# A graph network on one core: the second edge order beside the first's scatters, and a radial stage with its steps further ahead

## The diff under test

In the ordering stage the first chunk of places has 64 columns and the others 392 (before 404 each). The record number within the block has a buffer for each order (`number`, `number2`), and the step that writes it into the loaded records (`set_local`) is spread between the chunks of both orders, where it stood as one loop between the two orders. In the radial stage the records are loaded into a tile of their own, four macros ahead, and ScalarE copies the columns that TensorE turns; the weights have two buffers in PSUM and the turned features one; the gathers, turns, weights and inner layer run a macro further ahead, the inner layer stands before the sums, and the fold is a macro later. The store of the turned features is issued by ScalarE, and the second order's records are loaded for two macros at a time.

```diff
     T, NBK, M = e.T, e.NT, e.M
-    chunks = [(a, min(T, a + 404)) for a in range(0, T, 404)]
-    wide = chunks[0][1]
     PIECE, BUFS = min(T, 64), 3
+    wide = 392
+    chunks = [(0, PIECE)] + [(a, min(T, a + wide)) for a in range(PIECE, T, wide)]
     pieces = [(a, min(T, a + PIECE)) for a in range(0, T, PIECE)]
...
         dummy, dummy2 = sb("dummy", [P, fill, REC]), sb("dummy2", [P, fill, REC2])
-        number, block_of, ones = sb("number", [P, T], I32), sb("block", [P, T]), sb("ones", [P, T])
+        number, number2 = sb("number", [P, T], I32), sb("number2", [P, T], I32)
+        block_of, ones = sb("block", [P, T]), sb("ones", [P, T])
         junk = sb("junk", [P, 2, T])
...
                 b = k % BUFS
-                pool.wait_ge(places, (z - 1) // wide + 1)
+                pool.wait_ge(places, 1 + sum(c[0] < z for c in chunks[1:]))
                 pool.wait_ge(local_ready, k + 1)
...
-            def count_blocks(r, ids):
+            n_local = [0]
+
+            def set_locals(upto):
+                while n_local[0] < min(upto, len(pieces)):
+                    set_local(n_local[0])
+                    n_local[0] += 1
+
+            def count_blocks(r, ids, number):
                 chained(nc.vector.tensor_scalar(number[:, :], ids[:, :], 7, None, ALU.arith_shift_right))
...
             nc.vector.memset(ones[:, :], 1.0)
-            count_blocks(0, e.dst)
-            for k in range(min(BUFS, len(pieces))):
-                set_local(k)
+            count_blocks(0, e.dst, number)
+            set_locals(BUFS)
             dve.wait_ge(masks, 1)
...
                 place_chunk(0, c, to_int)
-            for k in range(min(BUFS, len(pieces)), len(pieces)):
-                set_local(k)
-            dve.wait_ge(local_ready, len(pieces))
+                set_locals(BUFS + c)
+            set_locals(BUFS + len(chunks))
             dve.wait_ge(places, len(chunks))
-            count_blocks(1, e.src)
+            count_blocks(1, e.src, number2)
+            set_locals(BUFS + len(chunks) + 1)
             starts_of(1, e.last_rows2, e.same2)
...
                 place_chunk(1, c, nothing)
+                set_locals(BUFS + len(chunks) + 2 + c)
             for k, (a, z) in enumerate(pieces):
+                set_locals(BUFS + 2 * len(chunks) + 1 + k)
                 after(dve, rec2_stored[k % 2], 16 * (k // 2))
...
                 nc.vector.tensor_copy(to[:, :, SRC2].bitcast(I32), e.dst[:, a:z])
-                nc.vector.tensor_copy(to[:, :, LOCAL2], number[:, a:z])
+                nc.vector.tensor_copy(to[:, :, LOCAL2], number2[:, a:z])
                 nc.vector.tensor_copy(to[:, :, ATTR2:ATTR2 + 4], e.y[:, a:z, :])
...
-        wide, rows_g = sb("records", [P, U, G, S + REC]), sb("gathered", [P, U, G, D])
-        feat, rec, turned = wide[:, :, :, 0:S], wide[:, :, :, S:], sb("turned", [P, U, G * P])
+        wide, rows_g = sb("features", [P, U, G, S + BY]), sb("gathered", [P, U, G, D])
+        feat, rec, turned = wide[:, :, :, 0:S], sb("records", [P, U, G, REC]), sb("turned", [P, U, G * P])
         act_h, eq = sb("hidden", [100, 2, G * P]), sb("same_node", [P, 2, G, P])
...
         acc, rec2 = sb("sums", [P, U, AW]), sb("records2", [P, U, REC2 + 1])
-        T, hid, pw = [ps(f"turned{b}") for b in range(2)], ps("hidden_linear"), ps("weights", 1024)
+        T, hid, pw = ps("turning"), ps("hidden_linear"), [ps(f"weights{b}", 1024) for b in range(2)]
         total = [ps(f"total{b}") for b in range(2)]
...
         ft_stored = [sem(f"features_stored{b}") for b in range(U)]
-        feat_made, T_made, T_copied = sem("feat_made"), sem("T_made"), sem("T_copied")
+        feat_made, placed, T_made, T_copied = sem("feat_made"), sem("placed"), sem("T_made"), sem("T_copied")
         hid_made, hid_act, w_made = sem("hidden_made"), sem("hidden_active"), sem("weights_made")
...
-            def features(b, i):
-                sp.wait_ge(T_copied, U * i + (b + 1))
-                sp.dma_start(e.ft[bass.ds((U * i + b) * FT, FT), :], turned[0:FT, b, :])\
-                    .then_inc(ft_stored[b], 16)
-
             def store(b, i):
...
             def load2(b, i):
-                after(sp, rec2_sent[b], 16 * i)
-                sp.dma_start(rec2[:, b, :], e.pre2[:, bass.ds((U * i + b) * (REC2 + 1), REC2 + 1)])\
-                    .then_inc(rec2_loaded[b], 16)
+                if b % 2 == 0:
+                    after(sp, rec2_sent[b], 16 * i)
+                    after(sp, rec2_sent[b + 1], 16 * i)
+                    sp.dma_start(rec2[:, b:b + 2, :].rearrange("p k r -> p (k r)"),
+                                 e.pre2[:, bass.ds((U * i + b) * (REC2 + 1), 2 * (REC2 + 1))])\
+                        .then_inc(rec2_loaded[b // 2], 16)
-            pipeline(sp, macros, (3, load), (2, load2), (1, features), (-1, store))
+            pipeline(sp, macros, (4, load), (2, load2), (-2, store))
             for b in range(U):
                 sp.wait_ge(stored[b], 16 * (macros // U))
-                sp.wait_ge(ft_stored[b], 16 * (macros // U))
...
             def send2(b, i):
-                pool.wait_ge(rec2_loaded[b], 16 * (i + 1))
+                pool.wait_ge(rec2_loaded[b // 2], 16 * (i + 1))
                 pool.sem_inc(pool_passed, 1)
...
-            pipeline(pool, macros, (2, gather), (0, send2))
+            pipeline(pool, macros, (3, gather), (0, send2))
             for b in range(U):
...
                 dve.wait_ge(rec_loaded[b], 16 * (i + 1))
+                after(dve, T_made, U * i + (b - U + 1))
                 nc.vector.tensor_tensor(feat[:, b].rearrange("p g (k r) -> p g k r", k=4),
...
                 dve.wait_ge(w_made, m + 1)
-                w = pw[:, :].rearrange("p (g w) -> p g w", g=G)
+                w = pw[b % 2][:, :].rearrange("p (g w) -> p g w", g=G)
                 src, y = rows_g[:, b, :, :], rec[:, b, :, ATTR:ATTR + 4]
...
             dve.wait_ge(acc_cleared, 1)
-            pipeline(dve, macros, (2, features), (1, messages), (0, fold))
+            pipeline(dve, macros, (3, features), (1, messages), (-1, fold))
...
         def _(act):
+            def place(b, i):
+                act.wait_ge(rec_loaded[b], 16 * (i + 1))
+                after(act, T_made, U * i + (b - U + 1))
+                nc.scalar.copy(wide[:, b, :, S:], rec[:, b, :, 0:BY]).then_inc(placed, 1)
+
             def turn(b, i):
...
                 after(act, hid_made, U * i + (b - U + 1))
-                nc.scalar.copy(turned[0:108, b, :], T[b % 2][0:108, :]).then_inc(T_copied, 1)
+                nc.scalar.copy(turned[0:108, b, :], T[0:108, :]).then_inc(T_copied, 1)
...
-            pipeline(act, macros, (2, turn), (2, hidden))
+            def features(b, i):
+                act.wait_ge(T_copied, U * i + (b + 1))
+                act.dma_start(e.ft[bass.ds((U * i + b) * FT, FT), :], turned[0:FT, b, :])\
+                    .then_inc(ft_stored[b], 16)
+
+            pipeline(act, macros, (3, turn), (3, hidden), (3, features), (4, place))
+            for b in range(U):
+                act.wait_ge(ft_stored[b], 16 * (macros // U))
...
                 pe.wait_ge(feat_made, U * i + (b + 1))
-                after(pe, T_copied, U * i + (b - 1))
+                pe.wait_ge(placed, U * i + (b + 1))
+                after(pe, T_copied, U * i + b)
                 pe.sem_inc(pe_passed, 1)
                 for g in range(G):
-                    last = nc.tensor.transpose(T[b % 2][0:S + BY, P * g:P * g + P], wide[:, b, g, 0:S + BY],
+                    last = nc.tensor.transpose(T[0:S + BY, P * g:P * g + P], wide[:, b, g, 0:S + BY],
                                                e.ident[:, :])
...
                 pe.wait_ge(hid_act, U * i + (b + 1))
-                after(pe, mid_made, U * i + b)
+                after(pe, mid_made, U * i + (b - 1))
                 for g in range(G):
-                    last = nc.tensor.matmul(pw[:, 256 * g:256 * g + W], act_h[:, b % 2, g * P:(g + 1) * P],
+                    last = nc.tensor.matmul(pw[b % 2][:, 256 * g:256 * g + W], act_h[:, b % 2, g * P:(g + 1) * P],
                                             e.wfc2[:, :], start=True, stop=True)
...
-            pipeline(pe, macros, (2, turn), (1, weights), (0, sums), (2, hidden))
+            pipeline(pe, macros, (3, turn), (2, weights), (3, hidden), (0, sums))
```

## The program it belongs to

```python
# first layer; x0 (64 scalars) and x1 (32 vectors of 3) per node
h0, h1 = x0 @ W_l1_0 * z / sqrt(64), (x1 . W_l1_1) * z / sqrt(32)
w = silu(edge_attr_12 @ W_fc1 / sqrt(12)) @ W_fc2 / sqrt(100)     # 192 weights per edge
w0, w1, w2, w3 = split(w, [64, 64, 32, 32])
e0, e1 = h0[src], h1[src]
y0, y1 = edge_attr_4[:, :1], edge_attr_4[:, 1:]
mid_s = concat(w0 * e0 * y0, w3 * (e1 . y1) / sqrt(3))
mid_v = concat((w1 * e0) x y1, w2 * e1 * y0)
ns, nv = segment_sum(mid_s, dst), segment_sum(mid_v, dst)
```

## Where the time went without the edit

| | |
|---|---|
| time, median of 3 (lowest, highest) | 23703.78 us (23681.05, 23711.75) |
| the profiled execution: time, span | 23669.03 us, 23667.3 us |
| busy share of the span: PE, VectorE, ScalarE, GpSimd | 75%, 68%, 30%, 62% |
| first scatter starts, last scatter starts | 596.1 us, 2804.7 us |
| idle time of GpSimd before the first scatter, ended by VectorE's first chunk of places | 193.5 us |

### One profiled run, no edit

How to read it: one execution, slowest core, us unless ns; L and a number is a source line. 1 busy time by engine, 2 the same in 40 slices (tenths; PEclk the granted TensorE clock), 3 DMA queues, 4 the chain that set the end, 5 groups by cost and what they waited for, 6 DMA issues and landing times. The chain is left out here.

```text
span 23667.3 us, 289165 instructions
## 1 busy us (share of the span) xinstructions
PE 17660.5 (75%) x71478; PEld 11576.9 (49%) x71478; DVE 16016.9 (68%) x29314; ACT 7149.3 (30%) x22162; POOL 14778.2 (62%) x12485
## 2 busy tenths in 40 slices
PE   3000067777777999999999999997888867777766
PEld 1000044444444555555555555554555555555555
DVE  4400666666655888888888888886555555654777
ACT  0000011111112444444444444443444422222111
POOL 0777545555543777777777777775777757775000
PEclk9999998888876888888888888887999989998666
DMA  4111033333332333333333333333555544444000
GB/s 154 43 51 51 24 91 98 98 98 98 98 85 67 84 82 81 82 81 82 81 82 81 82 81 82 82 82 83 145 144 144 138 118 114 115 114 101 8 8 9
DMA packets 1677627, 2038.34 MB, mean 86 GB/s; under 512 B 738646, under 2 KB 1178186, under 8 KB 1666966
## 3 DMA queue, kind: packets, MB, share of 16 engines
q0 software_dynamic: 550672, 962.87, 17.3%
q1 hardware_dynamic: 1106630, 999.26, 13.5%
q10 hardware_dynamic: 20160, 74.11, 0.8%
HBM read 1376.36 MB, written 658.69 MB: 86 GB/s over the span
## 5 line engine op out<-in xcount | busy, mean ns | idle before, releaser
L1677 POOL DMA_INDIRECT att_from_src<-table_src,att_records x1808 | 2519.4, 1393 | 1265.5 <-DMA att_records<-records 742.8
L1677 POOL DMA_INDIRECT att_from_dst<-table_dst,att_records x1808 | 2834.6, 1568 | 551.0 <-issue 551.0
L1449 POOL DMA_INDIRECT rad_gathered<-table,rad_records x1808 | 1789.9, 990 | 1669.8 <-DMA rad_records<-records 1135.5
L662 PE MATMUL lin_total<-lin_terms,lin_same_node 128*128 128x320 f32 x7232 | 2097.4, 447 | 420.7 <-issue 279.2
L778 PE MATMUL mes_total<-mes_terms,mes_same_node 128*128 128x272 f32 x7232 | 1869.2, 416 | 647.8 <-DVE mes_terms L742 646.0
L715 POOL DMA_INDIRECT mes_terms<-h,mes_records x1808 | 1915.4, 1059 | 609.4 <-issue 521.7
L605 POOL DMA_INDIRECT lin_gathered<-table,lin_records x1808 | 1910.9, 1057 | 607.5 <-issue 508.9
L375 POOL DMA_INDIRECT records<-bucket_records,bucket_place_i x1616 | 1717.9, 1063 | 685.8 <-issue 492.3
L778 PEld LDWEIGHTS mes_total<-mes_terms,mes_same_node 128*128 128x128 f32 x7232 | 1411.3, 200 | 1105.5 <-DVE mes_terms L742 662.1
L662 PEld LDWEIGHTS lin_total<-lin_terms,lin_same_node 128*128 128x128 f32 x7232 | 1381.3, 195 | 1136.7 <-issue 527.6
L1921 PE MATMUL att_front<-w_rbf,att_rbf 80*128 80x384 f32 x3616 | 1906.3, 691 | 18.8 <-DMA att_rbf<-features_ordered 16.8
(11 more groups left out here) (318 smaller groups left out, 40998.7 us busy)
## 6 DMA issues: line engine op xcount, KB each, us to landing
sums<-lin_sums SPq DMA_DIRECT2D x452, 320.0 KB
sums<-mes_sums SPq DMA_DIRECT2D x452, 272.0 KB
att_row<-features_ordered SPq DMA_DIRECT2D x452, 256.0 KB
sums<-rad_sums SPq DMA_DIRECT2D x452, 192.0 KB
features_ordered<-rad_turned SPq DMA_DIRECT2D x452, 166.0 KB
att_rbf<-features_ordered SPq DMA_DIRECT2D x452, 160.0 KB
rad_records<-records SPq DMA_DIRECT2D x452, 128.0 KB
att_records<-records SPq DMA_DIRECT2D x452, 128.0 KB
```

What stands on the lines that cost most here:

```text
L662: last = nc.tensor.matmul(total[b % 2][:, k, 0:HALF], eq[:, b % 2, g, :], terms[:, b % 2, g, 2 * k:2 * k + 2, :].rearrange("p k w -> p (k ...
L1449: pool.indirect_dma_start(out=rows_g[:, b, g, :], out_offset=None, in_=e.tab0[:, :], in_offset=bass.IndirectOffsetOnAxis(ap=rec[:, b, g, S ...
L1677: pool.indirect_dma_start(out=to[:, c, g, :], out_offset=None, in_=table[:, :], in_offset=bass.IndirectOffsetOnAxis(ap=rec[:, b, g, col:co ...
```

## Expected

Ordering was taken as bound by GpSimd's scatters plus VectorE's remaining second ordering, the radial stage by a ring of waits between VectorE and PE. 23,704 - 165 - 764 = 22,775 us, likely between 22,600 and 23,080 us.

## On the chip

Change in run time: -1.1%.

The kernel after takes 23422.61 us (median of 4 runs, 23400.82 to 23457.31), against 23694.6 us before (median of 4 runs too): ratio 0.9886, 95% interval 0.9869 to 0.9903. It is faster by 272 us, 1.1%, where 929 us were forecast, and its time lies above the range.

The account below looks back on a forecast made before the run.

Parts of the forecast that it names:

- The sum for the radial stage: Radial stage: period falls from 8.49 to 6.8 us a macro, 1.69 x 452 macros = 764 us gained.
- the ring: Radial stage: VectorE waits 2.06 us a macro for weights, PE 2.06 us for features following VectorE's messages; the change cuts this.
- the slowest engine by itself: Radial stage after the change: GpSimd needs 6.6 us a macro, PE 6.4 us; 6.8 us taken.
- five issue gaps: Radial stage: GpSimd's gaps of 0.305 us add 1.5 us to 5.1 us busy, 6.6 us a macro.
- Loads in whole rows and ScalarE's extra copy and DMA issue are off this path: Radial stage: these added loads, copy and issue lie off the path that sets the period; no time given to them.
- The ordering stage: Ordering stage: second order runs beside GpSimd's scatters; 225 us gone, about 80 us back, some 20 us sooner, net 165 us.
- a tail of 225 us: Ordering stage: VectorE orders alone after the last scatter, from near 2806 to about 3030 us; this goes, about 225 us.
- an earlier start: Ordering stage: the small first chunk starts GpSimd's scatters some 20 us sooner.
- The way to slower: Radial stage: denser VectorE slows transfers to 1.79 us or more, macros to 9.0 us or more; near 23,780 us; slower 0.03.

## Review

### Why the prediction was wrong

The forecast was 22,775 us and the kernel took 23422.6 us. The main cause: the radial stage has a bound that the prediction did not list, the store of the turned features. It is a transfer of 83 rows whose 2 KB packets start one after another, 84 ns each, as on one DMA engine of the 16: 6.97 us of every macro. The stage ran at 8.35 us a macro; that the other 1.38 us are further packets of the same engine is an estimate. With that store alone cut into 80 and 3 rows, the changed kernel took 22654.6 us instead of 23422.6 us, 768 us less by these medians and 750 us less by the ratios to the kernel before measured beside each (0.9569 and 0.9886), and its radial period fell from 8.35 to 6.72 us.

**The sum for the radial stage (wrong).** The forecast was that what is left without the ring is "the slowest engine by itself", 6.8 us a macro and 764 us gained. The step that failed is the list of what can be slowest: it held GpSimd, TensorE and VectorE and no DMA transfer. The row that it read showed for the DMA only the mean share of 16 engines (0.36), which cannot show one engine that is hardly ever idle. The stage went from 8.49 to 8.35 us a macro and gained 45 us. With the store spread, 6.72 us were measured, and the bound was GpSimd with its five issue gaps, forecast at 6.6 us. Those terms were sized well; the missing one hid them.

**"Loads in whole rows and ScalarE's extra copy and DMA issue are off this path" (wrong for the DMA issue, put at nothing without a row).** With the store's queue backed up, ScalarE's issue took 1.69 us in the median and 8.98 us at the longest, and the copy for TensorE's next turn stands behind it. But the place of the issue is not the cause. With the same 83-row store issued by SyncE the kernel took 23400.9 us, and the period stayed 8.35 us; only the engine that waits was another. The loads in whole rows and the copy were off the path, as forecast: with the store spread they were still there, and GpSimd was the bound.

**The ring (right).** The forecast read from the waits that VectorE waits 2.06 us a macro for weights that follow its own messages. In the kernel before with only the store spread, that ring showed by itself: 8.05 us a macro, a wait of 2.15 us for the weights in it, 23485.1 us in all. So each of the two bounds hides the other. Lifting the ring alone (the radial edits of the change, of which none was run apart) gained 45 us in this stage by the trace, lifting the store's bound alone 185 us (23670.0 us of the kernel before, measured beside it, against 23485.1), and lifting both a period of 6.72 us. The trace of before held two signs of it. SyncE's issue of the sums took 4.8 us in the median, 0.35 us once the store was spread: it was held up by the store ahead of it. And the wait next in length to the ring's two, from 3300 to 6700 us, was GpSimd's for the record load, which SyncE issues behind those sums; the prediction does not name it:

```profile
POOL rad_gathered L1449 <- DMA rad_records<-records: 772.3, 354, 2.7
```

**The ordering stage (right in kind, 45 us too small).** Forecast: a tail of 225 us gone, 20 us from an earlier start, 80 us given back as the scatters slow beside VectorE, net 165 us. Measured: from the last scatter to the first radial gather 274 us before and 29 us after, so 245 us; the scatters start 36 us sooner (the fill of the dummy records ends their wait now, no longer VectorE); and they take 72 us longer, 2280 us from first to last start instead of 2209. That is 0.23 us for each of the 306 us of VectorE's work that came beside them (834 us busy in that time instead of 528); forecast were 0.30 us for each of 270 us. Net 210 us of the 268 us by which the two spans differ.

**The way to slower** (every radial transfer as slow as a scatter beside VectorE, 1.79 us; the time given for it was 23,780 us, its terms add up to about 23,770) did not come: with the store spread and VectorE busy 87% of the time, GpSimd made a transfer every 1.34 us, gap included.

### What to carry to other kernels

Before the slowest engine is taken as what is left, add the DMA queue by queue: packets of a transfer times the time of one, divided by the engines it is really spread over, which the packet starts show. A row count whose divisors up to 16 are all small (83 here) can be cut into a multiple of 16 and a rest at the price of one more issue; 80 + 3 is the only cut that was run. A long DMA issue was here a wait behind earlier transfers; moving it to another engine moved the wait.

### What the runs showed of the hardware

- A DMA issue's time told of the queue, not of the transfer issued: the same store of the sums took 4.80 us to issue (median) behind the 83-row store, and 0.35 us behind the 80 + 3 rows, both in the kernel before. In the changed kernel it landed 12.1 us after its issue with the 83-row store on its queue, and 2.0 us after it with the store spread and on another queue; no run tells these two differences apart.
- The mean share of the DMA engines (0.35) and 100 GB/s gave no sign of the bound: with the store spread the stage moved 124 GB/s at a share of 0.47.
- TensorE's mean granted clock in the radial stage was 0.88 before, 0.84 after and 0.98 with the store spread, between its levels of 1.2 and 2.4 GHz. In the changed kernel the eight weight multiplications took 1.47 us in a run of macros without long waits, at a granted clock of 1.00, and 2.77 us after a wait of 4.60 us, at 0.50. So this wait cost again after its end; no run separated how much of the period such costs are.
- How the busy DMA engine spends the 1.38 us of a macro beyond its 83 packets was not measured: the records do not name the engine. An even share of the other queues' packet time would be 1.0 us (SyncE's) and 1.5 us (GpSimd's) a macro, an estimate.
